# A two-layer token tower: prologue without the bias rows, expert split on ScalarE and GpSimd, full-height bias products, new orders

**Profile.** How to read it: one execution, slowest core, us unless ns; L and a number is a source line. 1 busy time by engine, 2 the same in 40 slices (tenths; PEclk the granted TensorE clock), 3 DMA queues, 4 the chain that set the end, 5 groups by cost and what they waited for, 6 DMA issues and landing times.

```text
span 362.7 us, 7264 instructions
## 1 busy us (share of the span) xinstructions
PE 332.9 (92%) x2476; PEld 218.8 (60%) x2476; DVE 263.8 (73%) x970; ACT 180.6 (50%) x324; POOL 107.1 (30%) x163
## 2 busy tenths in 40 slices
PE   0999999999999999989997998899997899889995
PEld 0354785776797676766566575556563557555553
DVE  1779786676667768467727898778866779898667
ACT  4834543545724856747441576246341547654330
POOL 7223224141015333720074211630045103043241
PEclk9999999999999999999999999999999599999999
DMA  2873000000003000030224000030137000000001
GB/s 50 242 166 85 0 2 1 4 0 2 0 2 145 2 0 3 27 76 21 56 19 13 0 2 3 18 85 20 39 31 18 2 0 1 2 16 2 3 14 29
DMA packets 24207, 10.87 MB, mean 30 GB/s; under 512 B 18936, under 2 KB 22760, under 8 KB 24170
## 3 DMA queue, kind: packets, MB, share of 16 engines
q1 hardware_dynamic: 22682, 8.05, 9.3%
q0 software_dynamic: 1344, 2.36, 5.7%
q10 hardware_dynamic: 144, 0.00, 0.0%
HBM read 6.74 MB, written 3.67 MB: 29 GB/s over the span
## 4 chain that ended last, share of the span: by engine, by line
PE 47%; DVE 29%; issue 8%; POOL 6%; DMA 6%; ACT 2%; SPq 2%; DVEq 0%; POOLq 0%; ACTq 0%
PE bank L1398 43%; DVE st L995 4%; PE bank L1404 3%; DVE zf L1007 2%; DVE hn L1225 2%; DMA yg<-expert_outputs,idx_g 2%; DVE smx L1222 2%; POOL rstd L704 2%; DVE mv L998 2%; POOL expert_rows L736 2%; POOL yg L710 2%; DVE hn L1007 2%; DVE rden L1237 1%; DMA expert_outputs<-scan_io 1%; DVE w1p L1241 1%
## 5 line engine op out<-in xcount | busy, mean ns | idle before, releaser
L1398 PE MATMUL bank<-ones 128*128 128x512 f16 x307 | 82.8, 391 | 0.9 <-DVEq L1144 0.6
L1398 PEld LDWEIGHTS bank<-w,gT 128*128 128x128 f32 x512 | 60.1, 192 | 3.4 <-ACT gT L890 2.2
L1398 PE MATMUL bank<-w,gT 128*128 128x128 f32 x512 | 61.7, 276 | 0.1
L703 POOL TENSOR_SCALAR ve<-mv 128x4 f32<-128x4 f32 x36 | 11.4, 317 | 161.2 <-DVE mv L998 161.0
L890 ACT ACTIVATE gT<-bank,cols 128x512 f32<-128x512 f32 x64 | 40.1, 688 | 35.8 <-PE bank L1398 35.5
L1398 PEld LDWEIGHTS bank<-ones 128*128 128x128 f16 x307 | 29.7, 102 | 30.3 <-issue 8.2
L1398 PE MATMUL bank<-work,w1p 128*128 128x512 f16 x192 | 45.5, 379 | 1.0 <-ACT gT L890 0.4
L704 POOL TENSOR_TENSOR rstd<-ve,neg_half 128x4 f32<-128x4 f32 x36 | 38.4, 1067 | 3.0
L1398 PEld LDWEIGHTS bank<-work,w1p 128*128 128x128 f16 x192 | 18.0, 98 | 21.8 <-DVE work L1104 2.8
L710 POOL DMA_INDIRECT yg<-expert_outputs,idx_g x16 | 15.5, 972 | 47.9 <-DMA expert_outputs<-scan_io 43.7
L1007 DVE TENSOR_SCALAR hn<-stream,mv,rstd 128x128 f32<-128x128 f32 x64 | 17.7, 342 | 11.9 <-POOL rstd L704 11.5
(11 more groups left out here) (241 smaller groups left out, 617.4 us busy)
## 6 DMA issues: line engine op xcount, KB each, us to landing
...
```

The lines of the kernel that those rows point to most:

```text
L703: link(nc.gpsimd.tensor_scalar_add(ve[:, k % LB, :], mv[:, k % LB, :, 1], eps))
L1398: return nc.tensor.matmul(o_, l_, r_, start=start, stop=stop)
```

**Old kernel.**

| | before |
|---|---|
| median of 3 runs (lowest, highest) | 362.56 us (361.38, 364.16) |
| the profiled execution, its time / its span | 364.58 us / 362.7 us |
| PE busy, matmuls | 332.9 us (92%), 2476 |
| of it idle matmuls and other products of ones, 128x512 | 82.8 us, 307 |
| DVE busy | 263.8 us (73%) |
| ACT busy | 180.6 us (50%) |
| POOL busy | 107.1 us (30%) |
| mean granted TensorE clock, share of full speed | 0.985 |

**Task.**

```python
x = emb[tokens]
x = x + fast_memory(x, tokens != 0, W_upd, b_upd, W_f, b_f, decay)  # linear scan over the sequence
x = ln(x) * norm_g + norm_b
for i in range(4):
    h = gelu(ln_i(x) @ cms_W1[i] + cms_b1[i])                       # 128 -> 512
    x = x + h @ cms_W2[i] + cms_b2[i]
h = x @ head_W + head_b                                             # 128 -> 64
h = h + softmax_attention(layernorm(h))        # per sequence of 128
h = h + top1_experts(layernorm(h))             # 8 experts 64 -> 256 -> 64, relu, at most 320 tokens per expert
h = h + window_attention(layernorm(h))         # windows of 64, 8 heads of 8, relative bias, projection
h = h + top2_experts(layernorm(h))             # 6 experts 64 -> 64 -> 64 -> 64, router of 32
```

**Patch.** Four things. (1) The transposition of the bias rows, with its wait for seven transfers, becomes a job `cols` after the first `embed`; the inputs of the embedding get semaphores of their own, so that each job waits for its own transfer; ScalarE takes the decay's exponential ahead of the embedding's copy, and VectorE the decay ahead of the tables. (2) In `mid` ScalarE evicts each bank twice, in float32 and in float16, and GpSimd subtracts; VectorE has no part in it. (3) The pair of bias rows is a tile of 128 rows in place of 33, and the projection adds its bias with one product for the group in place of four. (4) All four orders are new, and the idle matmuls go from 307 at 82 places to 274 at 69 places (the counts of WARM).

```diff
 WARM
-tokens:2=1 tokens:3=6 memory:1=12 embed:1=3 memory:2=18 turn:0=1 embed:2=17 down:0.0=5 down:2.0=2 turn:3=2
...
+cols:0=3 turn:0=1 memory:3=23 up:0.0=22 embed:3=2 down:1.0=2 turn:2=3 up:2.0=5 down:4.0=1 down:5.0=1
...
 ORDER_PE
-tokens:0 tokens:1 tokens:2 memory:0 memory:1 embed:0 tokens:3 embed:1 memory:2 turn:0 memory:3 embed:2 up:0.0 up:0.1 turn:1 down:0.0 down:0.1 down:0.2
...
+tokens:0 memory:0 tokens:1 tokens:2 tokens:3 memory:1 embed:0 cols:0 memory:2 memory:3 embed:1 turn:0 up:0.0 embed:2 up:0.1 embed:3 down:0.0 turn:1
...
 ORDER_DVE
-w1:0 memory:0 w1:1 memory:1 embed:0 stream:0 norm:0 embed:1 memory:2 stream:1 turn:0 memory:3 norm:1 w1:2 embed:2 turn:1 w1:3 add:0 norm:2 stream:2
...
+memory:0 memory:1 embed:0 stream:0 memory:2 norm:0 w1:0 embed:1 memory:3 turn:0 stream:1 embed:2 norm:1 embed:3 turn:1 w1:1 stream:2 add:0 norm:2
...
-        bias_p = sb("bias_p", [BR, BN], F16)
+        bias_p = sb("bias_p", [P, BN], F16)
...
 sync
-            sp.dma_start(w_upd[:, :], a["L0_tok_W_upd"]).then_inc(in_emb, 16)
-            sp.dma_start(b_upd[:, :], over_partitions(a["L0_tok_b_upd"], V)).then_inc(in_emb, 16)
-            sp.dma_start(b_f[:, :], over_partitions(a["L0_tok_b_f"], V)).then_inc(in_emb, 16)
+            sp.dma_start(w_upd[:, :], a["L0_tok_W_upd"]).then_inc(in_upd, 16)
+            sp.dma_start(b_upd[:, :], over_partitions(a["L0_tok_b_upd"], V)).then_inc(in_b, 16)
+            sp.dma_start(b_f[:, :], over_partitions(a["L0_tok_b_f"], V)).then_inc(in_b, 16)
...
 gpsimd
+                if what == "mid":
+                    b, e = n
+                    m = b * E + e
+                    wide.wait_read(pool, ("em", b, e, EC - 1))
+                    if m >= 2:
+                        pool.wait_ge(outp.filled, outp.number(("ey", (m - 2) // E, (m - 2) % E)))
+                    signal(nc.gpsimd.tensor_tensor(hmp[:, m % 2, 1, :, :], hm[:, m % 2, :, :], hmp[:, m % 2, 0, :, :], ALU.subtract), hmp_ready, m + 1)
...
 scalar
                 if what == "mid":
-                        if m >= 2:
+                        if m >= 2 and c == 0:
                             act.wait_ge(hmp_ready, m - 1)
-                        nc.scalar.activation(hm[:, m % 2, c, :], wide.bank(("em", b, e, c))[:, 0:CAP], ACT.Relu, scale=1.0 / WS16,
-                                             bias=cols[:, R_E1 + e * EC + c:R_E1 + e * EC + c + 1]).then_inc(wide.freed["act"], 1)
+                            act.wait_ge(outp.filled, outp.number(("ey", (m - 2) // E, (m - 2) % E)))
+                        for hidden in (hm[:, m % 2, c, :], hmp[:, m % 2, 0, c, :]):
+                            last = nc.scalar.activation(hidden, wide.bank(("em", b, e, c))[:, 0:CAP], ACT.Relu, scale=1.0 / WS16,
+                                                        bias=cols[:, R_E1 + e * EC + c:R_E1 + e * EC + c + 1])
+                        last.then_inc(wide.freed["act"], 1)
...
 vector
-                    link(v.tensor_copy(hmp[:, m % 2, 0, :, :], hm[:, m % 2, :, :]))
-                    v.tensor_tensor(hmp[:, m % 2, 1, :, :], hm[:, m % 2, :, :], hmp[:, m % 2, 0, :, :], ALU.subtract).then_inc(hmp_ready, 1)
...
 tensor
-            pe.wait_ge(in_emb, 64)
+            pe.wait_ge(in_emb, 16)
             turns("emb", [emb[:, :]], D)
-            pe.wait_ge(in_rows, 112)
-            turns("rows", [rows[:, :]], P)
+            pe.wait_ge(in_upd, 16)
             turn.wait_read(pe, "emb")
             mm(outp.bank("table")[0:V, 0:D], embT[:, :], w_upd[:, :]).then_inc(outp.filled, 1)
...
+                if what == "cols":
+                    pe.wait_ge(in_rows, 112)
+                    turns("rows", [rows[:, :]], P)
...
+                    mm(outp.bank(("proj", g))[:, 0:GT * W], ones16[:, :], bm(bias_p[:, 0:W], GT), stop=False)
                     for j in range(GT):
                         b = outp.bank(("proj", g))[:, j * W:(j + 1) * W]
-                        mm(b, ones16[0:BR, :], bias_p[:, 0:W], stop=False)
...
-                    mm(b[:, 0:X * W], ones16[0:BR, :], bias_p[:, W:BN], stop=False)
+                    mm(b[:, 0:X * W], ones16[:, :], bias_p[:, W:BN], stop=False)
```

More of the change, by code:

```diff
@@ L24 @@
 WARM = """
-tokens:2=1 tokens:3=6 memory:1=12 embed:1=3 memory:2=18 turn:0=1 embed:2=17 down:0.0=5 down:2.0=2 turn:3=2
[L26 to L33, removed]
+cols:0=3 turn:0=1 memory:3=23 up:0.0=22 embed:3=2 down:1.0=2 turn:2=3 up:2.0=5 down:4.0=1 down:5.0=1
+down:6.0=2 up:10.0=1 up:10.1=1 fturn:0=10 gate:0=1 up:11.0=1 gate:1=12 up:12.0=2 up:12.1=1 place:1=7
@@ new lines @@
+turn:13=7 mid:0.3=2 turn:14=1 down:15.0=4 xturn:3=5 keys:0=3 head:3=5 values:0=1 scores:0=13 score:2=4
+scores:1=1 zturn:3=4 context:2=10 score:3=6 turn_a1:1=2 scores:3=2 context:3=3 keys:1=2 fturn:3=3 gate:3=1
+turned:2=1 place:3=4 turn_o:0=1 turned:6=1 slots:1.2=1 slots:1.3=1 out:1.0=3 out:1.2=6 out:1.4=6 out:1.6=6
+first:0.1=1 first:0.2=1 second:0.0=5 second:0.1=2 second:0.2=2 keys:2=2 queries:2=2 third:0.0=24 rows:2=1 third:1.1=2
+logits:2=1 second:2.0=1 first:2.2=1 first:3.1=1 logits:3=3 second:3.1=1 third:2.1=3 third:3.1=2 third:3.3=9
@@ L34 @@
 """
 ORDER_PE = """
-tokens:0 tokens:1 tokens:2 memory:0 memory:1 embed:0 tokens:3 embed:1 memory:2 turn:0 memory:3 embed:2 up:0.0 up:0.1 turn:1 down:0.0 down:0.1 down:0.2
-down:0.3 up:1.0 up:1.1 embed:3 down:1.0 turn:2 down:1.1 down:1.2 up:2.0 up:2.1 down:1.3 down:2.0 down:2.1 down:2.2 down:2.3 turn:3 up:3.0 up:3.1
-turn:4 down:3.0 down:3.1 down:3.2 down:3.3 up:4.0 up:4.1 prep:4 down:4.0 down:4.1 turn:5 down:4.2 down:4.3 up:5.0 up:5.1 down:5.0 down:5.1 down:5.2
-down:5.3 turn:6 up:6.0 up:6.1 turn:7 turn:8 down:6.0 down:6.1 down:6.2 down:6.3 up:7.0 up:7.1 turn:9 xturn:0 up:8.0 up:8.1 down:7.0 down:7.1 down:7.2
@@ new lines @@
+down:0.1 down:0.2 up:1.0 up:1.1 down:0.3 down:1.0 down:1.1 down:1.2 down:1.3 turn:2 up:2.0 up:2.1 turn:3 down:2.0 down:2.1 down:2.2 down:2.3 up:3.0
+up:3.1 prep:4 down:3.0 down:3.1 turn:4 down:3.2 down:3.3 up:4.0 up:4.1 down:4.0 down:4.1 turn:5 down:4.2 down:4.3 up:5.0 up:5.1 down:5.0 down:5.1
+turn:6 down:5.2 down:5.3 up:6.0 up:6.1 down:6.0 down:6.1 turn:7 down:6.2 down:6.3 up:7.0 xturn:0 turn:8 up:7.1 turn:9 head:0 down:7.0 down:7.1
+down:7.2 down:7.3 up:8.0 up:8.1 xturn:1 up:9.0 head:1 up:9.1 down:8.0 down:8.1 down:8.2 down:8.3 zturn:0 zturn:1 down:9.0 down:9.1 score:0 down:9.2
@@ new lines @@
+down:9.3 turn:10 context:0 score:1 up:10.0 up:10.1 context:1 turn:11 fturn:0 up:11.0 gate:0 down:10.0 down:10.1 down:10.2 down:10.3 place:0 up:11.1
+fturn:1 gate:1 place:1 turn:12 down:11.0 down:11.1 down:11.2 down:11.3 up:12.0 up:12.1 turn:13 down:12.0 down:12.1 down:12.2 up:13.0 down:12.3
+slots:0.0 slots:0.1 up:13.1 slots:0.2 slots:0.3 mid:0.0 mid:0.1 down:13.0 down:13.1 down:13.2 down:13.3 out:0.0 mid:0.2 slots:0.4 turn:14 out:0.1
+mid:0.3 out:0.2 mid:0.4 up:14.0 up:14.1 out:0.3 mid:0.5 out:0.4 mid:0.6 down:14.0 turn:15 down:14.1 down:14.2 down:14.3 out:0.5 mid:0.7 out:0.6
@@ new lines @@
+xturn:2 up:15.0 head:2 out:0.7 up:15.1 down:15.0 down:15.1 down:15.2 down:15.3 xturn:3 head:3 zturn:2 score:2 context:2 zturn:3 score:3 context:3
+turn_a1:0 keys:0 queries:0 scores:0 scores:1 turn_a1:1 fturn:2 values:0 gate:2 scores:2 fturn:3 queries:1 place:2 keys:1 turned:0 gate:3 scores:3
+place:3 turned:1 applied:0 scores:4 turned:2 applied:1 scores:5 scores:6 turned:3 applied:2 applied:3 turned:4 turned:5 values:1 turn_o:0 applied:4
+slots:1.0 project:0 slots:1.1 mid:1.0 slots:1.2 slots:1.3 mid:1.1 scores:7 out:1.0 mid:1.2 out:1.1 slots:1.4 mid:1.3 out:1.2 mid:1.4 rows:0 out:1.3
@@ new lines @@
+mid:1.5 out:1.4 mid:1.6 out:1.5 mid:1.7 router:0 first:0.0 out:1.6 out:1.7 turned:6 applied:5 turned:7 applied:6 applied:7 first:0.1 first:0.2
+logits:0 turn_o:1 second:0.0 project:1 second:0.1 second:0.2 third:0.0 third:0.1 turn_a1:2 keys:2 queries:2 rows:1 third:0.2 values:2 scores:8
+scores:9 first:1.0 router:1 scores:10 turned:8 scores:11 applied:8 turn_a1:3 turned:9 third:0.3 keys:3 queries:3 logits:1 turned:10 applied:9
+turned:11 first:1.1 scores:12 scores:13 scores:14 applied:10 applied:11 second:1.0 scores:15 turn_o:2 values:3 turned:12 turned:13 first:1.2 project:2
@@ L56 @@
+applied:12 turned:14 second:1.1 applied:13 turned:15 applied:14 applied:15 second:1.2 third:1.0 turn_o:3 third:1.1 project:3 rows:2 third:1.2
+third:1.3 first:2.0 first:2.1 first:2.2 router:2 second:2.0 second:2.1 second:2.2 rows:3 logits:2 first:3.0 router:3 first:3.1 first:3.2 third:2.0
+logits:3 second:3.0 second:3.1 second:3.2 third:2.1 third:2.2 third:2.3 third:3.0 third:3.1 third:3.2 third:3.3
 """
 ORDER_ACT = """
-tokens:0 tokens:1 tokens:2 tokens:3 turn:0 up:0.0 up:0.1 turn:1 up:1.0 up:1.1 turn:2 up:2.0 up:2.1 turn:3 up:3.0 up:3.1 turn:4 up:4.0 up:4.1 prep:4
@@ L59 @@
[L59 to L66, removed]
@@ L67 @@
-turned:12 weights:14 turned:13 weights:15 first:1.0 turned:14 first:1.1 turned:15 second:1.0 first:1.2 second:1.1 rows:2 turn_o:3 logits:1 choice:1
```

(87 more changed lines are left out.)

**Effect.** New time over old: 0.966, so faster.

The changed kernel takes 349.8 us (median of 4 runs, 348.09 to 353.1) against 362.46 us; the ratio is 0.966 (95% interval 0.961 to 0.970), so about 12.4 us are gone. The profiled execution has a span of 346.9 us against 362.7 us.

The account below looks back on a forecast made before the run. It took the prologue to be held by in-order TensorE behind the bias rows, and the experts by a ScalarE-GpSimd loop. Sum: 362.6 - 6 + 1 + 2.5 - 1.5 = 358.6 us; predicted 358.5, range 353 to 364 us.

Parts of the forecast that it names:

- prologue -6 + 1: Prologue: first token product about 4 us earlier, scans and norms 2 us; one idle run may take 1 us back.
- experts +2.5: Experts: two-buffer loop through ScalarE and GpSimd, 2.7 against about 2.4 us per expert; half hidden, +2.5 us in all.
- freer engines -1.5: Thirty-three fewer idle matmuls and a freer VectorE behind the experts should give 1 to 1.5 us.
- shorter by too little to count: Bias products: the forecast took their change as too small to count and gave it no term in the sum.
- The case named as the strongest way to slower: Experts' loop exposed in both halves, +4 us each, prologue's gain lost: about 366 us; slower by over 1% 0.14.
- such a wait at the weights: Prologue, within the slower case of about 366 us: its gain is waited away at the weights.

**Why the prediction was wrong.**

The forecast was 358.5 us, 4 us faster, as a sum of prologue -6 + 1, experts +2.5 and freer engines -1.5; the bias products stood in it with nothing. The direction was right, the time 349.8 us lies outside the range of 353 to 364 us.

The main cause is a sum that put one of its two largest terms at nothing and held the other far too small. Alone in the kernel before, the full-height bias products took off 4.9 us (ratio 0.986, 358.53 against 363.34 us). The new orders with their idle matmuls took off 4.0 us alone by the ratio (0.989), 1.1 by the medians, and some 2 to 4 us against executions of the kernel before at the same granted clock. With the parts in, they are worth far more: all three parts in the old orders and with the old idle matmuls took 363.33 us (ratio 1.000), and with the new ones 349.8 us. The unchained prologue alone gave 1.8 us (ratio 0.995).

Multiplied, the three ratios of bias products, orders and prologue give 0.9706; the changed kernel with only the experts' split put back on VectorE, which has just these three, measured 0.971. So close an agreement is partly luck: the three intervals together leave some 2.7 us open to either side (an estimate), by the medians the three give 7.2 of 10.8 us, and taken out of the changed kernel one at a time the bias products cost only 2 us and the prologue 2 to 3 us. That the parts simply add is not shown. The split gives the remaining 2 us (ratio 0.971 to 0.966, with intervals that overlap), but only in the new orders.

**The bias products, "shorter by too little to count", were the largest miss.** The forecast gave no reason. The product's own time bears it out, 0.33 us with 33 rows and with 128; what it left out are the neighbours. Between products of 128 rows, one of 33 rows stops the overlap of weight load and product on both sides: a third-layer job of the top-2 experts (a bias product and six others) took 1.13 us, and 0.82 us with 128 rows. With the 33 rows put back in these jobs alone, and their number unchanged, it was 1.13 us again, so it is the height. One projection with its four short bias products took from 239.75 to 240.84 us, 1.09 us; with one full-height product it takes from 232.79 to 233.13 us, 0.34 us. Sixteen jobs and four projections are 16 x 0.31 + 4 x 0.75, an estimate of some 8 us of TensorE, nearly all in the last third, where TensorE of the kernel before was busy without a gap from 330 to 355 us. 4.9 us of them reached the end there. The Trainium skill, TensorEngine Tiling (Array Packing), section Key Properties, says that changing the tiling mode drains TensorE, and the section Available Configurations lists modes with heights of 32, 64 and 128 rows; neither says which mode a product of 33 rows is given. If it is one of the smaller ones, each short product between full ones pays such a change twice. The trace agrees in the gaps, 0.42 us of idle weight port ahead and 0.17 us behind; that the drain is what fills them no run here separates.

**The experts (+2.5 us): the mechanism was right, the stage was taken by itself.** The forecast moved the split of the hidden values from VectorE to ScalarE and GpSimd and expected each expert to come round more slowly. In the old orders the split does cost: with all three parts in them the kernel took 363.33 us, no better than before, and the two stretches from the first expert eviction to the first gather grew by 2.35 and 4.14 us against the kernel with the unchained prologue alone. ScalarE was busy 20 us of each, VectorE only 8. The subtraction on GpSimd took 1.40 us, the forecast had 1.8. In the new orders the same split saves 2 us: the first stretch, which also holds work of steps 13 to 15, took 31.2 us with the split on VectorE and 29.5 us without. That the freed VectorE is the reason fits its busy time (21.3 and 12.6 us) and is not shown further. The next stretch, to the following scatter, fell from 45.2 us in the kernel before to 34.8 us with the split on either engine, so that is the orders' doing. The case named as the strongest way to slower, a loop exposed by 4 us per half, is in part what the old orders show; the new ones cover it.

**The prologue (-5 us net): too large.** The first normalised rows came at 21.03 us, where 20 to 21 was forecast, but the unchaining that was to bring this did so only in part. Alone it brought them to 24.14 us and the end 1.8 us forward: VectorE's old order still cast the first weights ahead of the first scan, and waited for their transfer until 10.57 us. The forecast had named such a wait at the weights, on its way to a slower kernel. Chained again in the new orders the kernel took 353.08 us, 2 to 3 us more, and its first Gelu came 3.9 us later than in the changed kernel, 1.4 us earlier than in the kernel before. So of the 5.3 us of head start the orders give the rest, and the right number for the first rows was in part luck.

**"Fewer idle matmuls and a freer VectorE, 1 to 1.5 us" was the whole share given to the new orders: too small.** They measured 4.0 us alone by the ratio, and they turn the parts together from 0.0 to 12.4 us. The new last third alone, behind the old front, took 363.35 us, no gain; but at a mean clock of 0.990 its one execution took 360.6 us, against 362.2 and 362.8 us before at 0.991, so this does not settle that its order gives nothing.

TensorE's clock is not the cause of the 12.4 us. In the two profiled executions it looks like one: before, the granted clock was 0.54 and 0.50 from 280 to 290 us, after TensorE had been busy 3.41 and 2.31 of 5 us from 275 to 285 us; after, it stays at 1.00 there and falls to 0.73 for 5 us from 290 us on. But over all runs the mean clock was 0.971 to 0.995 for the kernel before and 0.973 to 0.995 for the changed one, and at 0.995 their spans were 359.2 to 359.7 and 346.9 us. For single parts it does matter: with the orders alone the time was 357.9 to 358.8 us at a mean clock of 0.992 to 0.995 and 362.2 us or more at 0.981 and below. Behind the second gather, the same jobs with the same 538 matmuls took 91.0 us at a clock of 0.97 and 95.7 us at 0.93.

What stays open: which jobs of the new orders give their share, how much of it the idle matmuls are, and whether fewer idle matmuls bring the lower clock on. And with all else new the short bias products cost only about 2 us (351.51 us), the height of the third layer's alone 0.65 us by the medians, inside the spread; that more of the 8 us is hidden there because TensorE has gaps (busy 27.1 of the last 33.9 us, before 33.0 of the last 37.7) is argued, not shown.
